# Six layers of windowed attention on one core: probabilities turned on VectorE, inverse roots on ScalarE and GpSimd, and a new order of a slot

## The edit

The probabilities are transposed by VectorE in 32x32 blocks instead of by TensorE, and scores are laid out by head, one product per head and window with 64 rows. The values are multiplied with turned rows of the input, 32 rows a window. The inverse roots no longer come from steps on VectorE: ScalarE computes exp(-0.5 ln x), GpSimd refines it once, and GpSimd adds the two halves of the squares before VectorE sums them. Turned q and k, scores and values share four PSUM banks, with waits to hand them over. The steps of a slot are put in another order on every engine, some with other lags. Of the diff, renamed semaphores, tile declarations and the mask's layout are left out.

```diff
-    TURN_LAG, SCORE_LAG, WEIGH_LAG, COPY_LAG, VALUE_LAG, OUT_LAG = 4, 5, 6, 7, 10, 11
-    KEYS_LAG, ADD_LAG, NORM_LAG, SCALE_LAG = 3, 1, 2, 3
+    TURN_LAG, SCORE_LAG, WEIGH_LAG, VALUE_LAG, OUT_LAG = 4, 5, 6, 10, 11
+    KEYS_LAG, ADD_LAG, NORM_LAG, SCALE_LAG = 5, 1, 2, 3
...
-    STEPS = NEWTON + 1
+    STEPS = 4
...
-        RAW_A, RAW_B, TURN, SCORE, Z_A, Z_B, OUT, FFN = range(8)
+        RAW_A, RAW_B, OUT, FFN = 0, 1, 6, 7
+        SHARED = 2
+        Q_BANK, K_BANK, SCORE = SHARED, SHARED + 1, SHARED + 2
...
-                if half == 0 and u.g % 2 and u.g >= 3:
-                    pe.wait_ge(norm_step, STEPS * ((u.g - 1) // 2))
...
                     pe.wait_ge(scaled, u.g + 1)
-                    pe.wait_ge(windows_ready, u.g + 1)
-                else:
-                    pe.wait_ge(q_ready, u.g + 1)
+                    need(pe, z_ready, u.g + TURN_LAG - VALUE_LAG)
+                    need(pe, rows_ready, u.g + TURN_LAG - KEYS_LAG)
+                    if u.g < VALUE_LAG:
+                        need(pe, k_ready, u.g)
                 src = rot_a[:, u.a_buf].rearrange("p (t a d) -> p t a d", t=NT, a=2)
                 for t in range(NT):
-                    last = pe.transpose(psum[:, TURN, t * P:(t + 1) * P], src[:, t, j, :], ident[:])
+                    last = pe.transpose(psum[:, (Q_BANK, K_BANK)[j], t * P:(t + 1) * P], src[:, t, j, :], ident[:])
                 last.then_inc((q_turned, k_turned)[j], 1)
-            def turn_windows(u):
-                if u is None:
-                    return
-                need(pe, k_ready, u.g)
-                first, count, keys = window_part(u)
-                for i in range(count):
-                    w0 = W * (first + i)
-                    last = pe.transpose(psum[:keys, TURN, i * P:(i + 1) * P], xs[:, u.n % 2, w0:w0 + keys], ident[:])
-                last.then_inc(windows_turned, 1)
+            def take_shared(s):
+                if s - TURN_LAG < 0 or s - VALUE_LAG >= TOTAL:
+                    return
+                if s - TURN_LAG < TOTAL:
+                    pe.wait_ge(k_ready, s - TURN_LAG + 1)
+                else:
+                    pe.wait_ge(z_ready, s - VALUE_LAG)
+                    pe.wait_ge(rows_ready, min(s - KEYS_LAG, TOTAL))
+            def turn_rows(u):
+                if u is None:
+                    return
+                t, own = u.pair // 2, u.pair % 2
+                first = PAD + t * P - (0 if own else W)
+                pe.transpose(psum[:, SHARED, N // 2:N // 2 + P], xs[:, u.n % 2, first:first + P], ident[:]) \
+                    .then_inc(rows_turned, 1)
             def scores(u):
                 if u is None:
                     return
                 pe.wait_ge(k_ready, u.g + 1)
-                need(pe, p_ready, u.g - 1)
-                pe.matmul(psum[:, SCORE, :], identb[:], mask[:], start=True, stop=True)
+                need(pe, z_ready, u.g + SCORE_LAG - VALUE_LAG)
+                if u.g < VALUE_LAG:
+                    need(pe, centred, u.g)
+                for h in range(2):
+                    pe.matmul(psum[:, SCORE + h, :NT * GK], identb[:], mask[:], start=True, stop=True)
                 for t in range(NT):
                     for w in range(4):
-                        q0 = t * P + w * W
-                        last = pe.matmul(psum[W * w:W * w + W, SCORE, t * P:(t + 1) * P],
-                                         q_t[:, u.two, q0:q0 + W], k_t[:, u.two, :, q0:q0 + GK],
-                                         start=False, stop=True, skip_group_check=True)
+                        for h in range(2):
+                            q0, rows = t * P + w * W, slice(DH * h, DH * h + DH)
+                            last = pe.matmul(psum[W * w:W * w + W, SCORE + h, t * GK:(t + 1) * GK],
+                                             q_t[rows, u.two, q0:q0 + W], k_t[rows, u.two, q0:q0 + GK],
+                                             start=False, stop=True, skip_group_check=True)
                 last.then_inc(scored, 1)
-            def turn_probs(u):
-                if u is None:
-                    return
-                pe.wait_ge(weighed, u.g + 1)
-                if u.g + 1 < TOTAL:
-                    pe.wait_ge(centred, u.g + 2)
-                else:
-                    pe.wait_ge(p_ready, u.g)
-                for t in range(NT):
-                    last = pe.transpose(psum[:, SCORE, t * P:(t + 1) * P], probs[:, u.four, t * P:(t + 1) * P], ident[:])
-                last.then_inc(p_turned, 1)
-            def values(u):
-                if u is None:
-                    return
-                pe.wait_ge(p_ready, GROUP * (u.group + 1))
-                need(pe, z_ready, u.g)
-                for w in range(4):
-                    for h in range(2):
-                        rows = slice(DH * h, DH * h + DH)
-                        last = pe.matmul(psum[:, Z_A + h, w * P:(w + 1) * P],
-                                         windows[rows, u.n % 2, 4 * u.member + w + 2 - 2 * h, :],
-                                         probs_t[rows, u.group % 2, 4 * u.member + w].rearrange("p a q -> p (a q)"),
-                                         start=True, stop=True)
+            def values(u, s):
+                if u is None:
+                    return
+                pe.wait_ge(p_turned, GROUP * (u.group + 1))
+                if s - SCORE_LAG < TOTAL:
+                    pe.wait_ge(centred, s - SCORE_LAG + 1)
+                for own in range(2):
+                    for w in range(4):
+                        rows = slice(W * w, W * w + W)
+                        last = pe.matmul(psum[:, SHARED + w, 0:N // 2], rows_of[rows, u.n % 2, u.member, own, :],
+                                         probs_t[rows, u.group % 2, 2 * u.member + own].rearrange("p a h q -> p (a h q)"),
+                                         start=own == 0, stop=own == 1)
                 last.then_inc(zed, 1)
...
+                turn(unit_at(s, TURN_LAG), 0)
+                turn(unit_at(s, TURN_LAG), 1)
                 project(unit_at(s, 0), 0)
+                scores(unit_at(s, SCORE_LAG))
                 project(unit_at(s, 0), 1)
-                turn(unit_at(s, TURN_LAG), 0)
-                scores(unit_at(s, SCORE_LAG))
-                values(unit_at(s, VALUE_LAG))
-                turn(unit_at(s, TURN_LAG), 1)
                 ffn_first(s)
+                take_shared(s)
+                turn_rows(unit_at(s, KEYS_LAG))
+                values(unit_at(s, VALUE_LAG), s)
+                ffn_second(s)
                 project_out(unit_at(s, OUT_LAG))
-                turn_windows(unit_at(s, KEYS_LAG))
-                turn_probs(unit_at(s, WEIGH_LAG))
-                ffn_second(s)
...
+            def copy_turned(u, j):
+                if u is None:
+                    return
+                act.wait_ge((q_turned, k_turned)[j], u.g + 1)
+                if j == 0:
+                    need(act, scored, u.g - 1)
+                    act.copy(q_t[:, u.two, :], psum[:, Q_BANK, :]).then_inc(q_ready, 1)
+                else:
+                    act.copy(k_t[:, u.two, W:], psum[:, K_BANK, :]).then_inc(k_ready, 1)
+            def copy_rows(u):
+                if u is None:
+                    return
+                act.wait_ge(rows_turned, u.g + 1)
+                need(act, zed, PAIRS * (u.n - 2) + GROUP + u.pair // 2 + 1)
+                act.copy(rows_of[:, u.n % 2, u.pair // 2, u.pair % 2, :], psum[:, SHARED, N // 2:N // 2 + P]) \
+                    .then_inc(rows_ready, 1)
...
-                    last = act.copy(z_t[:, u.two, h].rearrange("p a (w q) -> p w a q", w=4),
-                                    psum[:, Z_A + h, :].rearrange("p (w a q) -> p w a q", w=4, a=GROUP))
+                for i in range(0, 4, 2):
+                    last = act.copy(z_t[:, u.two, :, i * W:(i + 2) * W].rearrange("p a (w q) -> p w a q", w=2),
+                                    psum[:, SHARED + i:SHARED + i + 2, 0:N // 2].rearrange("p w (a q) -> p w a q", q=W))
...
+            def seed_norms(s):
+                u = unit_at(s, NORM_LAG)
+                if u is None or u.two:
+                    return
+                k = u.g // 2
+                act.wait_ge(clamped, k + 1)
+                act.activation(norm_log[:], sums[:, k % 2, :], ACT.Ln).then_inc(logged, 1)
+                act.wait_ge(logged, k + 1)
+                need(act, scaled, 2 * (k - 4) + 2)
+                act.activation(rnorm[:, k % 4, :], norm_log[:], ACT.Exp, scale=-0.5).then_inc(seeded, 1)
+            def seed_variance(n):
+                if n is None:
+                    return
+                act.wait_ge(var_copied, n + 1)
+                act.activation(rstd_log[:], var[:], ACT.Ln).then_inc(var_logged, 1)
+                act.wait_ge(var_logged, n + 1)
+                need(act, rstd_spread, n)
+                act.activation(rstd[:], rstd_log[:], ACT.Exp, scale=-0.5).then_inc(var_seeded, 1)
...
```

(175 more changed lines are left out.)

55 lines of the change are left out of this document (16 added, 39 removed).

## The computation

```python
def attn_layer(x, Wqkv, qs, ksc, Wo):          # x is 8 x 512 x 128, 16 heads of 64
    q, k, v = jnp.split(x @ Wqkv, 3, -1)       # then split into heads
    q = l2norm(q) * qs                         # l2norm: t / max(norm(t), 1e-12)
    k = l2norm(k) * ksc
    q = q * cos * scale + rotate_half(q) * sin * scale
    k = k * cos / scale + rotate_half(k) * sin / scale
    # windows of 32 queries look at their own 32 keys and the 32 before
    sim = einsum(q, k) * 8, masked outside the band
    out = softmax(sim) @ v
    return out @ Wo

for i in range(6):
    x = attn_layer(shift_tokens(x), Wqkv[i], q_scale[i], k_scale[i], Wo[i]) + x
    x = ffn_layer(shift_tokens(x), ln_g[i], ln_b[i], W1[i], b1[i], W2[i], b2[i]) + x
# before it: a layer norm and a full causal attention; their sum is the output
```

## Where the time went without the edit

| What | Value |
|---|---|
| median of 3 runs | 4244.15 us (4242.29 to 4251.95) |
| profiled execution: time, and span of the trace | 4256.53 us, 4254.8 us |
| busy in the stretch 1500 to 2500 us: TensorE, VectorE, ScalarE, GpSimd | 969.85, 779.36, 700.54, 578.71 us |
| granted TensorE clock in that stretch | 1.00 of full speed |
| units weighed in that stretch | 108, one per 9.26 us |
| row maxima, centring, adding up (VectorE, each 128x512) | 682, 688, 678 ns |
| adding up the squares (VectorE, 128x1024) | 1211 ns |
| mask product (TensorE, bf16, 512 columns) | 379 ns |
| one PSUM copy of 128x512, one square (ScalarE) | 585, 600 ns |

### One profiled run, no edit

One profiled execution on the slowest core, in us unless ns is written; L12 is line 12 of the kernel. 1 busy time (PEld: TensorE's weight loads), 2 busy tenths in 40 slices (PEclk: granted clock), 3 DMA queues, 4 the chain that ended last, 5 costly groups with the idle time before them and its releaser, 6 DMA issues. The chain is left out here.

```text
span 4254.8 us, 100818 instructions
## 1 busy us (share of the span) xinstructions
PE 3916.9 (92%) x39488; PEld 3135.9 (74%) x39488; DVE 3122.6 (73%) x7181; ACT 2713.9 (64%) x4894; POOL 2073.6 (49%) x1217
## 2 busy tenths in 40 slices
PE   3787778999999999999999999999999999999997
PEld 2555546877887777777777877778787777877774
DVE  5555538877777877787777777777787777777872
ACT  0343445767677776767677676767767676767763
POOL 1000006655555655555565555655555655556550
PEclk7788989999999999999999999999999999999998
DMA  3222210000000000000000000000000000000000
GB/s 110 73 63 76 68 35 11 1 2 2 7 7 7 11 2 2 12 2 16 2 2 7 7 2 16 2 1 12 2 17 2 2 6 7 2 7 2 2 2 21
DMA packets 70627, 66.46 MB, mean 16 GB/s; under 512 B 5374, under 2 KB 65020, under 8 KB 70140
## 3 DMA queue, kind: packets, MB, share of 16 engines
q1 hardware_dynamic: 70156, 60.00, 5.1%
HBM read 38.76 MB, written 21.23 MB: 14 GB/s over the span
## 5 line engine op out<-in xcount | busy, mean ns | idle before, releaser
L1261 POOL TENSOR_TENSOR rot_a<-rot_a,rot_b 128x1024 f32<-128x1024 f32 x384 | 907.9, 2364 | 315.2 <-DVE rot_b L1082 312.0
L1278 POOL TENSOR_TENSOR probs<-probs,rden 128x512 f32<-128x512 f32 x384 | 400.4, 1043 | 1185.1 <-DVE rden L1150 1185.1
L703 PE MATMUL psum<-wqk,xs 128*128 128x256 f32 x3072 | 748.1, 387 | 82.9 <-ACT xs L917 42.2
L788 PEld LDWEIGHTS psum<-z_t,m_of 128*128 128x128 f32 x6144 | 734.4, 192 | 115.9 <-issue 114.4
L970 ACT COPY z_t<-psum 128x512 f32<-128x512 f32 x768 | 412.3, 588 | 625.4 <-PE psum L770 625.4
L1082 DVE TENSOR_TENSOR rot_a<-psum,rotary_table 128x512 f32<-128x512 f32 x768 | 526.1, 685 | 353.3 <-ACT sq L933 346.8
L788 PE MATMUL psum<-z_t,m_of 128*128 128x128 f32 x6144 | 749.6, 275 | 0.0
L703 PEld LDWEIGHTS psum<-wqk,xs 128*128 128x128 f32 x3072 | 568.9, 192 | 233.8 <-issue 115.6
L1270 POOL TENSOR_TENSOR rot_a<-rot_a,rnorm 128x1024 f32<-128x1024 f32 x384 | 730.7, 1903 | 0.0
L933 ACT ACTIVATE sq<-psum 128x512 f32<-128x512 f32 x768 | 448.0, 599 | 282.2 <-PE psum L703 282.1
L719 PE MATMUL psum<-ident,rot_a 128*128 128x128 f32 x3072 | 483.9, 280 | 49.8 <-ACT windows L955 49.0
(11 more groups left out here) (131 smaller groups left out, 6026.6 us busy)
## 6 DMA issues: line engine op xcount, KB each, us to landing
att_scratch<-att_parts SPq DMA_DIRECT2D x48, 384.0 KB, 3.3
att_stacked<-att_scratch SPq DMA_DIRECT2D x32, 576.0 KB
wqk<-w_qkv SPq DMA_DIRECT2D x24, 256.0 KB, 3.4
wvt<-w_vt SPq DMA_DIRECT2D x6, 512.0 KB, 4.8
wo<-w_o SPq DMA_DIRECT2D x6, 512.0 KB, 5.9
out<-x_rows SPq DMA_DIRECT2D x8, 256.0 KB, 3.4
w<-w SPq DMA_DIRECT2D x6, 341.0 KB
w<-w SPq DMA_DIRECT2D x12, 64.0 KB
```

Of the source, the lines that this page charges most:

```text
L703: last = pe.matmul(psum[:, RAW_A + half, i * 2 * P:(i + 1) * 2 * P], xs[:, u.n % 2, PAD + t * P:PAD + (t + 1) * P], wqk[:, u.pair].rearran ...
L788: last = pe.matmul(psum[:, OUT, u.member * P:(u.member + 1) * P], m_of[:, u.layer % 2, h, GROUP * second + i, :], z_t[:, u.two, h, i, :], ...
L1261: pool.tensor_tensor(a, a, b[:, :, ::-1, :], ALU.add).then_inc(rotated, 1)
L1278: pool.tensor_tensor(p, p, rden[:, u.two, :].unsqueeze(2).broadcast_to([P, 8, GK]), ALU.mult) \
```

## Measured

The kernel now needs 50.9% more time.

The changed kernel takes 6,412.73 us (median of 4 runs, 6,407.01 to 6,418.39) against 4,248.05 us for the kernel before on the same chip: 1.509 times the time, 95% interval 1.506 to 1.512. The direction of the prediction was right; the time lies 263 us above the range.

The account below looks back on a forecast made before the run. The prediction took a loop through one slot to bound the kernel: 13.4 us against 9.26, times 384 slots, about 1,590 us more, or 5,830. It set the likeliest case a little below, 5,750 us, range 5,400 to 6,150.

Parts of the forecast that it names:

- this loop: Chain through one slot over TensorE, VectorE and GpSimd, no step overlapping another: 13.1 us with handovers, 13.4 with gating.
- TensorE's term of the sum: TensorE, turns start to maxima start: turns 1.1, half a projection 0.85, mask and scores 1.8, together 3.75 us.
- a lower clock: TensorE, idle a third of each slot, may be granted a lower clock: more time, no size given.
- mask and scores: On TensorE, behind turns and half a projection: 1.4 to 2.2 us, taken as 1.8.
- The turns: On TensorE at the start of a slot: 1.1 us, twice a group of four, 0.54 apart.
- the term for the feed-forward steps: In two slots of eight a gating on VectorE stands in between: 1.3 us each, 0.3 a slot.
- The maxima-to-rotation part: On VectorE: maxima and centring about 1.4 us, then four multiplications 2.4 us, together 3.8.
- GpSimd's root steps: On GpSimd, with its halving of squares: said to fit beside the loop, so nothing added.
- scaling to the next turns: GpSimd's scaling, which frees the turns of the next slot: 1.90 us.
- the sum, 5,830 us: Whole kernel: 13.4 us a slot against 9.26, 384 slots times 4.14, about 1,590 us more.
- this work gets a little lighter: TensorE loses four turns of probabilities and one of about two window turns; scores cost nothing to 0.9 us more.
- the rival: From the experiments: TensorE's new work, with its lower clock and four shared banks, sets the time; no chance given.

## Review

### Why the prediction had the cause right and the time too low

**The main cause of the outcome, +2,165 us, is a loop of waits through one slot.** TensorE turns q and k, but only when GpSimd has scaled them; behind the turns and half a projection come the scores; VectorE takes the maxima of those scores, centres and multiplies; behind the multiplications GpSimd rotates, then weighs, then scales, and only then do the next turns start. Each engine runs its steps in program order, so one slot lasts as long as the whole chain, 14.93 us, where the kernel before needed 9.26 us, with TensorE busy 97% of the time: 5.67 us in each of 384 slots, 2,177 us. The proof is one moved line: with GpSimd's scaling at the head of its slot, where it waits for the chain of the slot before, the kernel took 4,731 us instead of 6,413 with exactly the same work. And with the rotation moved one slot back, out of the chain, it took 5,975 us. The prediction named this loop, its order, and that it would bound; that part was right, and no luck.

**The step that failed is TensorE's term of the sum, 3.75 us from the start of the turns to the maxima: it measured 4.73 us.** Two errors of opposite sign lie in it. First, a lower clock was named as something that could add to the time and was priced at nothing. In most slots TensorE idles 3.3 to 5.9 us, waiting for the scaling, and the turns that follow run at the lower of the clock's two levels, 1.2 GHz: eight turns took 1.97 us after 3.31 us of idle time and 1.09 us after 0.70. These are the very instructions of the loop, so all of the slowness counts. With 24 idle products of bf16 put into that time in six slots of eight, the part took 3.18 us on the mean, the granted clock rose from 0.83 to 0.95, and the kernel took 5,802 us: 611 us less, 1.6 us a slot. The Trainium skill, in "TensorE: Matmul & The Clock Gate", section "What's actually happening" of Part 1, says that "the default state is throttled, and activity releases the throttle"; the trace agrees, at 1.97 us against 1.09. Second, the part at full clock was put too long, at 3.75 us where it is 3.00 in a plain slot. Nearly all of that is mask and scores, for which I had allowed 1.8 us because 64 small instructions replace 32: they took 1.10 us until the next product started, the scores alone 0.79, where the 32 wider ones before took 1.0. The turns took 0.93 us where I had put 1.1: a group of four was taken as 0.54 us, and the trace of the kernel before has 0.44 to 0.49 us from its start to that of the next product.

**The second step that failed is the term for the feed-forward steps, 0.3 us a slot, where they cost 1.0 us.** The maxima-to-rotation part is 3.95 us in a plain slot, as predicted (3.8 and handovers), but 4.47 on the mean. Two slots of eight with a gating in between take 1.3 us more each, as estimated. A third takes 1.4 us more for the root steps of the variance, which now stand on GpSimd ahead of the rotation; the prediction had said that GpSimd's root steps fit beside the loop, and in this slot they do not. And scaling to the next turns is 1.95 us in a plain slot but 3.22 in the slot with the gelu, where the turns wait for copies behind it, and 4.47 in that with the variance, where most of the excess is again the clock: with the idle time filled it was 2.09. The prediction did not look at those two slots.

**So the sum, 5,830 us, was right by luck for a chip that keeps its clock.** With the idle time filled the kernel took 5,802 us. But there a plain slot took 12.2 us where the sum had 13.1, and the rarer slots added 1.0 us on the mean where 0.3 had been allowed: two errors that nearly cancel. What lies between 5,802 and 6,413 us is what the filling gave back of the clock; by an estimate another 0.2 us a slot is still lost to it there, since one slot of eight takes 4.5 us from turns to maxima instead of 3.0. The top of the range, 6,150 us, left 320 us above the sum, about half of what the clock took.

**TensorE's work in the new layout is not what costs.** The prediction read from the diff that this work gets a little lighter; the rival was that it costs the time. Three moved lines answer it, with all of the new work in place: the scaling first in GpSimd's slot, and two more on top of it. Putting the gelu with its two table loads behind the copies that the turns wait for took away 197 us, from 4,731 to 4,534. Putting the output projection ahead of the variance product took away another 217 us, to 4,317. That is 1.8% more than before, so about 2,096 of the 2,165 us come from the order of the steps. TensorE is then busy 8.6 us a slot, 9.0 in the kernel before: the small saving exists. The four shared PSUM banks have a part in it, though: the turns wait for those copies because the copies empty the banks that the turns write, so what a late copy costs is the price of handing over the banks.

**What stays open.** The last 1.8%. In that kernel ScalarE still waits 114 us of 1,000 for GpSimd to clamp the sums of squares before it may take their logarithm, and holds back the copies behind it; TensorE's turns still wait 74 us for those copies. The turns that end the slot behind that of the variance wait 3.0 us, and then the lower clock is back: the eight turns take 1.94 us, the granted clock from turns to maxima is 0.66, and that part lasts 4.5 us instead of 2.95. Spread over eight slots that is an estimate of 0.2 us, as much as the 9.47 us of a mean slot lie above the 9.26 before. That the clamping causes the wait, and that the wait with its clock is the whole of the rest, is read from the order of the lines and was not tried.

### What to carry to other kernels

In a software pipeline over engines that run in order, list for every wait the step that satisfies it, follow it back until an engine's step comes round again, and divide the durations round that loop by the number of slots that it spans: the slot can be no shorter than the longest of these quotients and of the engines' sums. A step placed before or behind another on an engine changes by how many slots one divides (here 14.9 us over one slot, or over two). When a loop leaves TensorE idle for microseconds and the instructions behind the idle time lie in the loop, put a price on the lower clock at once: here turns and half a projection took 3.43 us instead of 1.80. And look at the rare slots as well as the plain ones: here 4.0 us of gelu and table loads ahead of a copy that others wait for made one slot in eight 13.4 us long, and 9.2 us once they stood behind it.

### What the runs showed of the hardware that was not expected

Useless work made the kernel 9.5% faster: 24 bf16 products of 256 columns in six of eight slots, 6,413 to 5,802 us, because they kept the clock of the products that count (granted clock 0.95 in the layer stage instead of 0.83).

The 64 small instructions of the scores (64 rows and 32 columns of weights, 64 columns moving, alternating between the row halves, over the four column groups of the array) took 0.79 us at full clock from the first start to the start of the next product (2,618.86 to 2,619.65), 12 ns each on the mean. The 32 instructions of 128 rows and 128 moving columns in the kernel before, over the same column groups, took 1.01 us (2,411.00 to 2,412.01), 32 ns each. The Trainium skill, "TensorE: Matmul & The Clock Gate", section "Wait — 56ns, not 53.3ns?", puts the spacing of starts at no less than about 25 ns however small a product is. In this trace products that go to different parts of the array in turn come at half that, and the measurement decides; which property of the layout does it was not tried apart.

A change of the activation table took 1.28 us here, and the gelu began 1.29 us after the load had (2,604.37 to 2,605.66); no further time is seen around it.
